# A node histogram with its matmul operands exchanged, and 28 more tiles projected between its batches

### What does this kernel compute?

```python
def _L0_gnn_ref(x, W, b, src, dst):
    out_deg = jax.ops.segment_sum(ones, src, num_segments=N)
    in_deg = jax.ops.segment_sum(ones, dst, num_segments=N)
    out_norm = jnp.clip(out_deg, 1.0, None) ** (-0.5)
    in_norm = jnp.clip(in_deg, 1.0, None) ** (-0.5)
    h = x
    for i in range(k_hop):
        h = h * out_norm[:, None]
        h = jax.ops.segment_sum(h[src], dst, num_segments=N)
        h = h * in_norm[:, None]
        h = h @ W[i] + b[i]
        ...
h = jnp.maximum(_layernorm(x, axis=-1), 0.0)
x = x + _L0_gnn_ref(h, L0_gnn_W, L0_gnn_b, src, dst)
h = jnp.maximum(_layernorm(x, axis=-1), 0.0)
x = x + _L1_gnn_ref(h, L1_gnn_W1, ...)
```

### What does the change do?

The one-hot rows of the high bits (49 columns) become the stationary operand of the histogram's products and those of the low bits (128 columns) the moving one, so the counts come out turned; DVE copies them to `nb`, TensorE turns them back. One tile goes through TensorE after each of the batches 9 to 36, so that 36 of the 49 tiles are done between batches; ACT takes them five steps later in its own order. ACT makes all rectified rows, POOL none, and POOL only issues its 14 row gathers there. DVE scales five blocks in place of three. The chunk turns go with the last tiles, two of them behind the last tile.

```diff
--- before.py
+++ after.py
@@ -50,10 +50,14 @@
 RING = GB * G
 U = 64
 LOW, HIGH = 128, 49
-T_EARLY = {1: 1, 2: 1, 3: 2, 4: 1, 5: 3}
+T_FIRST = {1: 1, 2: 1, 3: 2, 4: 1, 5: 3}
+T_EARLY = {**T_FIRST, **{i: 1 for i in range(9, 37)}}
+FIRST = sum(T_FIRST.values())
 EARLY = sum(T_EARLY.values())
 T_ROOT = EARLY
-OWN = 3
+OWN = 5
+T_LATER = 5
+POOL_X = []
 LAG = NT - 1
 AHEAD = 3
 OHR = 4
@@ -677,13 +681,10 @@
                 pool.indirect_dma_start(b3(row)[:, b, :], None, tab,
                                         bass.IndirectOffsetOnAxis(ap=ci[:, b:b + 1], axis=0)).then_inc(sem_in, 16)
 
-            for t in range(NT):
-                pool.wait_ge(ln_stats, t + 1)
+            for n in range(2 * SB):
+                pool.wait_ge(ln_stats, 8 + 2 * n)
                 pool.nop(nofuse=True)
-                nc.gpsimd.tensor_scalar(xa[:, t, :], xa[:, t, :], stat3[:, t, 0:1], 0.0, ALU.add, ALU.max
-                                        ).then_inc(x_ready, 1)
-                if t >= 8 and t % 2 == 0 and (t - 8) // 2 < 2 * SB:
-                    step_rows((t - 8) // 2)
+                step_rows(n)
 
             def clear(k):
 
@@ -780,6 +781,8 @@
                     act.wait_ge(act_chain, base + t + 1)
                     nc.scalar.activation(scrap[:, (2 + t % 2) * C:(3 + t % 2) * C], xa[:, t, :], ACT.Square,
                                          bias=stat3[:, t, 0:1], accum_out=stat3[:, t, 1:2]).then_inc(ln_stats, 1)
+                    if t not in POOL_X:
+                        nc.scalar.activation(xa[:, t, :], xa[:, t, :], ACT.Relu, bias=stat3[:, t, 0:1]).then_inc(x_ready, 1)
 
             def copy_projected(t):
 
@@ -794,7 +797,7 @@
             copied = 0
             for s in range(NT + 1):
                 statistics(s)
-                if 3 <= s < 3 + EARLY:
+                if copied < EARLY and s == copied + 3 + (T_LATER if copied >= FIRST else 0):
                     copy_rows_T(0, copied)
                     if copied:
                         copy_projected(copied - 1)
@@ -807,9 +810,9 @@
 
             for t in range(copied, NT):
                 copy_rows_T(0, t)
-                copy_projected(t - 1)
                 if t == T_ROOT:
                     root(norms[:, :], 1)
+                copy_projected(t - 1)
             copy_projected(NT - 1)
 
             def neighbour_keys(s):
@@ -1041,14 +1044,14 @@
         def _(pe):
             pe.wait_ge(consts, 2)
 
-            nc.tensor.matmul(psad[0:LOW, 0:HIGH], zero_b[:, 0:LOW], zero_b[:, 0:HIGH], start=True, stop=False,
+            nc.tensor.matmul(psad[0:HIGH, 0:LOW], zero_b[:, 0:HIGH], zero_b[:, 0:LOW], start=True, stop=False,
                              skip_group_check=True).then_inc(products_done, CR)
             nc.tensor.matmul(psb[:, 0:2], ident[:, :], ident[:, 0:2], start=True, stop=True).then_inc(hist_done, 2)
             nc.tensor.matmul(psb[:, 0:2], ident[:, :], ident[:, 0:2], start=True, stop=True).then_inc(logits_done, 2)
             def hist(i):
                 pe.wait_ge(hist_onehots, i + 1)
                 for j in range(HB):
-                    mm = nc.tensor.matmul(psad[0:LOW, 0:HIGH], oh_lo[:, i % 2, :, j], oh_hi[:, i % 2, :, j], start=False,
+                    mm = nc.tensor.matmul(psad[0:HIGH, 0:LOW], oh_hi[:, i % 2, :, j], oh_lo[:, i % 2, :, j], start=False,
                                           stop=False, skip_group_check=True)
                 mm.then_inc(hist_done, 1)
 
@@ -1061,7 +1064,7 @@
                 elif m:
                     pe.wait_ge(nb_ready, (m - 1) * NT + t + 1)
                 else:
-                    pe.wait_ge(x_ready, t + 1)
+                    pe.wait_ge(x_ready, t + 1 - len([u for u in POOL_X if u <= t]))
 
                 past(pe, rows_T_copied, m * NT + t - 1)
                 for b in range(2):
@@ -1123,14 +1126,16 @@
                 for _ in range(T_EARLY.get(i, 0)):
                     tile(t)
                     t += 1
-            nc.tensor.matmul(psad[0:LOW, 0:HIGH], zero_b[:, 0:LOW], zero_b[:, 0:HIGH], start=False, stop=True,
+            nc.tensor.matmul(psad[0:HIGH, 0:LOW], zero_b[:, 0:HIGH], zero_b[:, 0:LOW], start=False, stop=True,
                              skip_group_check=True).then_inc(hist_done, 1)
+            pe.wait_ge(counts_read, 2)
+            nc.tensor.transpose(psb[:, 2 * P:2 * P + HIGH], nb[0:HIGH, 0:P], ident[0:HIGH, 0:HIGH]).then_inc(counts_sum, 1)
             tile(t)
-            for n in range(NT - 1 - t):
-                tile(t + 1 + n)
-                if n < KB + SB:
-                    chunk_turn(n)
-            assert NT - 1 - t > KB + SB
+            for n in range(KB + SB):
+                if t + 1 + n < NT:
+                    tile(t + 1 + n)
+                chunk_turn(n)
+            assert NT - 1 - t <= KB + SB
             multiply(0, NT - 1, wc, C)
 
             pe.wait_ge(rowsT_read, KB + SB)
@@ -1364,10 +1369,12 @@
 
             dve.wait_ge(hist_done, 2 * NH + 3)
             dve.wait_ge(chunk_rows_in, 48)
+            nc.vector.tensor_copy(nb[0:HIGH, 0:P], psad[0:HIGH, 0:LOW]).then_inc(counts_read, 1)
             nc.vector.tensor_scalar(crowf, csrc[:, :], float(N - 1), None, ALU.min).then_inc(rowsf_ready, 1)
             dve.wait_ge(ln_stats, NT)
             link(nc.vector.tensor_scalar(rstd[:, :], stat3[:, :, 1], 1.0 / C, EPS, ALU.mult, ALU.add))
-            nc.vector.tensor_scalar(onorm[:, :], psad[:, 0:NT], 1.0, None, ALU.max).then_inc(norm_in, 1)
+            dve.wait_ge(counts_sum, 2)
+            nc.vector.tensor_scalar(onorm[:, :], psb[:, 2 * P:2 * P + HIGH], 1.0, None, ALU.max).then_inc(norm_in, 1)
 
             dve.wait_ge(dst_steps_in, 16 * SB)
             tb = t128.rearrange("p (b o) -> p b o", o=1).to_broadcast([P, SB, P])
```

### What does the profiler show before the change?

How to read it: one execution, slowest core, us unless ns; L and a number is a source line. 1 busy time by engine, 2 the same in 40 slices (tenths; PEclk the granted TensorE clock), 3 DMA queues, 4 the chain that set the end, 5 groups by cost and what they waited for, 6 DMA issues and landing times. The chain is left out here.

```text
span 5629.9 us, 78431 instructions
## 1 busy us (share of the span) xinstructions
PE 4336.6 (77%) x14997; PEld 2490.6 (44%) x14997; DVE 3899.4 (69%) x12181; ACT 2128.5 (38%) x7094; POOL 4154.7 (74%) x4276
## 2 busy tenths in 40 slices
PE   8777787778888788677878877777777767777773
PEld 7433333353333335333333355545454545545542
DVE  7566666666666665666666668888787777788778
ACT  4000000020000002000000078888888688888884
POOL 8677777777777777777777757777777477777775
PEclk7776766686666768776666678888888888888787
DMA  2443333333333333433333354444444344444445
GB/s 92 118 111 105 105 105 105 105 109 105 105 105 105 105 105 97 134 106 105 105 105 106 105 164 110 109 110 110 110 110 122 109 110 109 110 109 109 109 109 172
DMA packets 309577, 625.10 MB, mean 111 GB/s; under 512 B 85322, under 2 KB 180408, under 8 KB 309080
## 3 DMA queue, kind: packets, MB, share of 16 engines
q0 software_dynamic: 192928, 530.18, 33.7%
q1 hardware_dynamic: 109800, 88.52, 5.0%
q10 hardware_dynamic: 6384, 1.39, 0.2%
HBM read 573.24 MB, written 47.33 MB: 110 GB/s over the span
## 5 line engine op out<-in xcount | busy, mean ns | idle before, releaser
L1156 PE MATMUL main<-ring,oh 128*128 x4992 | 2334.2, 587 | 632.2 <-ACTq L868 593.5
L706 POOL DMA_INDIRECT ring<-conv_tab,csrc x2346 | 2227.7, 950 | 747.2 <-issue 440.6
L1449 DVE TENSOR_TENSOR acc<-acc,main 128x264 f32 (+2 forms) x4160 | 1754.4, 422 | 999.5 <-PE main L1156 922.4
L718 POOL DMA_INDIRECT ring<-attn_tab,sidx x1664 | 1604.7, 964 | 552.5 <-issue 365.9
L1156 PEld LDWEIGHTS main<-ring,oh 128*128 128x128 f32 x4992 | 1119.3, 267 | 1843.9 <-issue 1781.1
L1259 PE MATMUL main<-ring,oh 128*128 128x264 f32 x3328 | 1243.1, 489 | 119.5 <-ACT ring L993 100.0
L1443 DVE TENSOR_SCALAR oh<-iota,dloc 128x128 f32<-128x128 f32 x2505 | 809.1, 323 | 162.2 <-DVE acc L1449 76.1
L993 ACT ACTIVATE ring<-ring 128x64 f32<-128x64 f32 x3328 | 908.3, 341 | 0.0
L1259 PEld LDWEIGHTS main<-ring,oh 128*128 128x128 f32 x3328 | 616.5, 227 | 295.3 <-DVE ring L1795 210.7
L971 ACT ACTIVATE oh<-iota,dloc 128x128 f32<-128x128 f32 x1664 | 528.0, 393 | 2.6 <-DMA attn_tab<-oh 2.6
L1795 DVE TENSOR_TENSOR ring<-ring 128x128 f32<-128x128 f32 x1664 | 478.1, 293 | 46.3
(11 more groups left out here) (216 smaller groups left out, 2980.6 us busy)
## 6 DMA issues: line engine op xcount, KB each, us to landing
ring<-conv_tab,csrc POOLq DMA_INDIRECT x2346, 2.8
ring<-attn_tab,sidx POOLq DMA_INDIRECT x1664
ring<-attn_tab SPq DMA_DIRECT2D x14, 896.0 KB, 8.6
conv_tab<-oh SPq DMA_DIRECT2D x12, 896.0 KB, 4.0
flag_room<-start_rows SPq DMA_DIRECT2D x416, 8.0 KB
flag_room<-end_rows SPq DMA_DIRECT2D x416, 8.0 KB
x_tab<-acc SPq DMA_DIRECT2D x7, 896.0 KB
oh<-x_tab SPq DMA_DIRECT2D x7, 896.0 KB
```

Of the source, the lines that this page charges most:

```text
L706: pool.indirect_dma_start(ring3[:, c % U, 0:C], None, conv_tab[k], bass.IndirectOffsetOnAxis(ap=csrc[:, c:c + 1], axis=0)).then_inc(gather ...
L718: pool.indirect_dma_start(ring3[:, j, 0:TW], None, attn_tab[l], bass.IndirectOffsetOnAxis(ap=sidx[:, i * GB * G + j:i * GB * G + j + 1], a ...
L1156: nc.tensor.matmul(main[s % 4][:, 0:width], oh[:, (s % OHR) * P:(s % OHR + 1) * P], ring[:, bass.ds(slots[s % 8], width)], start=True, sto ...
L1449: nc.vector.tensor_tensor(a, a, main[k][:, 0:width], ALU.add).then_inc(added, 1)
```

### What were the times without the change?

| what | value |
|---|---|
| time, median of 3 runs | 5629.48 us (5627.24 to 5630.99) |
| the profiled execution: its time, its span | 5631.71 us, 5629.9 us |
| PE, DVE, ACT, POOL busy over the whole span | 77%, 69%, 38%, 74% |
| ACT in the preparation: rectify-like activation of a tile (line 781), copy `aT<-pso` (765), copy `acc<-main` (788) | 520, 367, 375 ns each |
| POOL: centring and rectifying of a tile (line 683) | 49 times, 1984 ns each |
| DVE: scaling a block of seven tiles (line 1381) | 3 times, 2232 ns each |
| `oscale` written (line 1388) | 115.69 to 116.14 us |
| chunk turns of TensorE (line 1110), between tiles after the histogram | 14, 283 ns each |
| tables stored, 896 KB a store, issue to landing | 4.0 us (median) |

### What did the forecast say?

The prediction took DVE's one-hot rows to bound the histogram at 2.21 us a batch, with TensorE nearly as full. 12 us less behind the histogram and likely 6 us more in it gave 5623 us, 8 times in 10 between 5611 and 5646.

### Faster or slower?

New time over old: 1.0292, so slower.

The changed kernel takes 5798.22 us (median of 8 runs, 5792.83 to 5801.72) against 5634.54 us for the kernel before (8 runs). The ratio is 1.0292, 95% interval 1.028 to 1.0303: 163.7 us more.

What follows compares the result with a forecast made beforehand.

Steps and rivals of the forecast that it cites:

- the load of the 128 stationary columns: In the old histogram's products on TensorE: this weight load, not the clock, set the 101 ns a product.
- the price of a batch and of a period: Histogram on TensorE: batch 1.2 to 1.6 us, with a 1.09 us tile 2.3 to 2.7 us, against 2.21 us.
- a product with 128 moving columns: Histogram on TensorE after the exchange: may take 60 to 80 ns, as the load shrinks with 49 stationary columns.
- strongest way to slower: Histogram: strided moving columns cost the old load's 2.04 us a batch; period 3.1 us, 25 us more, 13 net: 5642 us.
- the clock to stay full: TensorE in the histogram: full clock expected, as with tiles between batches at 20 to 40 us; no separate size given.
- ACT wouldn't bind: Histogram period: ACT needs 2.1 us for statistics, the rectified row and two copies, so it doesn't bind.
- the stretch from the end of the histogram to the last store landed: End of the preparation: only 13 tiles stay behind the histogram, so 52.5 us becomes some 40 us, 12 us saved.

### Why was the prediction wrong?

Forecast were 5623 us, 5611 to 5646; measured were 5798.22 us.

The main cause of the slowdown: TensorE takes about 1.84 ns for every moving column that is read 40 bytes from the one before it. A histogram product has a stationary operand, which a weight load brings in, and a moving one, and the one-hot rows lie so that each operand is every 20th bf16 element. Before, 49 such columns moved and a product took 93 ns; exchanged, 128 move and it takes 237 ns. With the changed kernel altered only so that the 128 moving columns are read side by side (the counts are then wrong, the instructions the same), a product took 97 ns and the kernel 18 us more than before in place of 163.7. With the exchange alone, put into the kernel before, it took 103.8 us more.

- The prediction said that the load of the 128 stationary columns set the old product, 101 ns by its count (2.04 us over 20; from start to start it is 1.86 us, 93 ns). This step failed, and with it the price of a batch and of a period. It was read from a batch that took 2.04 us even at full clock. From start to start a batch took 1.86 us at clock 1.00 (29.10 to 30.96 us) and 1.89 us at 0.50 (108.00 to 109.89 us): that shows that the clock didn't set it, but not that the load did. With the 49 moving columns side by side and the spaced load of 128 kept, a product took 60 ns; with the load read side by side and the moving columns spaced, 89 ns.
- It therefore priced a product with 128 moving columns at 60 to 80 ns, for which it named no row, a batch at 1.2 to 1.6 us and a period of batch and tile at 2.3 to 2.7 us. Measured: 237 ns, 4.74 us and 7.07 us. Against 2.21 us before, 28 periods are 136 us more, where 3 to 14 us were forecast; the 12 batches without a late tile add some 30 us, and the histogram closed 172.8 us later in all. The price was too low even without the gaps: with the 128 moving columns side by side a product took 97 ns and a period 3.18 us.
- Its strongest way to slower named the spaced moving columns, but let 128 of them cost what the old product cost, 2.04 us a batch. A cost by the column, 101 ns for 49 of them, would have given 264 ns for 128. The row of the old batch had both numbers, the 2.04 us and the 49 columns; the sum was not made. This is why the measured time lay far outside the range.
- It expected the clock to stay full. This step failed too. After the change the granted clock was 0.50 in the stretch from 120 to 140 us and 0.74 from 80 to 100 us, and the tile between two batches ran at 0.50 and took 2.33 us (82.71 to 85.04). That came with the slow products: with the old operands and the same tiles between batches the clock was 1.00 from 60 to 120 us and the tile took 1.11 us. So some 28 x 1.2 = 34 us of the loss are the half clock's, on top of the spaced reading. The reading itself doesn't depend on the clock: a batch of the changed kernel took 4.74 us at a granted clock of 1.00 (39.54 to 44.28 us) and 4.75 us at 0.50 (106.24 to 110.99 us).
- It said that ACT wouldn't bind. Right: ACT was busy for 5 to 6 of 20 us in the changed kernel (80 to 260 us), and for 14 of 20 with the old operands (60 to 120 us).
- It said that the stretch from the end of the histogram to the last store landed would shrink from 52.5 to some 40 us. The mechanism was right: 43.6 us measured, 42.5 us with the old operands. DVE's scaling ended 30.7 us after the histogram, 31 us in the prediction's count; the stores behind it needed 12.9 us and not 10, since most of the table is now written at the end: from 313.45 to 326.34 us the DMA engines were full, at 324 GB/s; before the change they were 0.51 full over the last 11 us ahead of the clearing. The gain was 9 to 10 us, not 12.

The new order of the work (tiles between the batches, rectified rows by ACT, five blocks scaled by DVE) didn't make the loss by itself. With the old operands put back and all else of the change kept, the kernel took 5634.50 us, 13 us more than before, and its parts are read straight from the trace: the histogram closed 22.2 us later, as TensorE's 1.86 us for a batch and 1.11 us for a tile exceed DVE's 2.21 us, and 10 us came back behind it. With the old operands and the 49 moving columns side by side (60 ns a product; the counts are wrong) the histogram closed at 109.50 us, as early as before, and the preparation was 8.1 us shorter in the trace.

The two parts make each other dearer. The exchange alone cost 103.8 us and the order alone 13 us, 117 us together; measured were 163.7 us. An estimate from the same rows covers the rest: 28 tiles at half clock, 1.22 us longer each, are 34 us, and the 0.35 us that the old batch left free in DVE's 2.21 us, in which a part of each tile hid, are gone, another 10 us.

The Trainium skill, page "Advanced Engine Details and Errata", section "SBUF Cachelines", says that SBUF has 16-byte lines and that an access that goes to another line each time pays a penalty. The runs agree in direction: with 40 bytes between elements every moving column is in another line, and the 128-column product took 237 ns against 97 ns side by side. For the stationary operand at the same spacing they show hardly any penalty, 3 to 4 ns a product. Whether the step lies at 16 bytes wasn't tried.

The Trainium skill, page "TensorE: Matmul & The Clock Gate", section "Weight-path perf modes — Fast Weight Load (FWL) and DoubleRow", says that a bf16 load of a full 128 columns runs about twice as fast, and that it may be strided. The Trainium skill, same page, section "LDWEIGHTS (loading the stationary operand)", has the rule that a load takes its columns over 1.2 in ns, by which an estimate for 128 columns is 107 ns for the load alone, and 53 ns at twice the speed. The trace fits the second: a whole product with a spaced load of 128 columns took 60 ns. Which kind of load ran, no run here shows by itself.

### What carries over to other kernels?

When the operands of a matmul are read with gaps, as here at 40 bytes, the number of moving columns sets the time: let the shorter operand be the moving one, or have the producer write the moving columns side by side. When a group of matmuls takes the same time at both clocks, price its parts by the column before exchanging the operands: the load and the moving read are two suspects, and only one of them shrinks. Work put between batches is free only if the engine has room in a period; compare the sum with the period of the engine that bounds it.

### What did the hardware show unexpectedly?

- A moving bf16 column read 40 bytes from the one before it cost 1.84 ns (237 ns a product with 128 of them, 93 ns with 49). It did so at either clock: a batch of 20 took 4.75 us at a granted clock of 0.50 and 4.74 us at 1.00 with 128 columns, 1.89 and 1.86 us with 49. The stationary operand at the same spacing cost 3 to 4 ns a product more than side by side (237 against 234, 93 against 89).
- With 128 moving columns side by side and a load of 49 spaced columns, a product still took 97 ns at a clock of 1.00, more than the 60 ns of the opposite case with a load of 128 spaced columns and 49 moving side by side. What sets these 97 ns, the spaced 49-column load or the 128 moving columns, no run here tells apart.
- With the same instructions between the batches, the granted clock went with the reading: 0.50 to 0.74 in the stretches from 80 to 260 us of the changed kernel, 1.00 from 60 to 120 us with the 128 moving columns side by side. TensorE was busy for 20.00 of 20 us in both. Histogram products with no tile between them ran at 0.50 in either form (40 to 100 us before the change at 93 ns a product, 80 to 200 us with the exchange alone at 231 ns). The profile's busy share doesn't tell which clock is granted.
